# Graph attention and expert layer on one core: the order of TensorE's two kinds of work inside a step of the edge loop

**Trace summary.** How to read it: one execution, slowest core, us unless ns; L and a number is a source line. 1 busy time by engine, 2 the same in 40 slices (tenths; PEclk the granted TensorE clock), 3 DMA queues, 4 the chain that set the end, 5 groups by cost and what they waited for, 6 DMA issues and landing times.

```text
span 2349.6 us, 35174 instructions
## 1 busy us (share of the span) xinstructions
PE 1795.2 (76%) x11014; PEld 1301.0 (55%) x11014; DVE 1081.1 (46%) x2125; ACT 761.2 (32%) x1409; POOL 1260.5 (54%) x1272
## 2 busy tenths in 40 slices
PE   6767679889889898889898887652069999999600
PEld 3334346656656565556565555551048999989500
DVE  3313356656656666656566566244011111111298
ACT  2213243443434433434334433510003433434200
POOL 3324677777777777777777774007741222222210
PEclk9878799999999999999999999755558999999855
DMA  8225688887787877877887876004324254474565
GB/s 206 70 76 152 188 243 239 246 244 228 244 243 230 245 242 233 246 235 236 246 245 233 243 234 142 3 0 118 93 66 142 72 174 125 139 263 142 143 149 128
DMA packets 198377, 419.77 MB, mean 179 GB/s; under 512 B 33711, under 2 KB 104427, under 8 KB 198283
## 3 DMA queue, kind: packets, MB, share of 16 engines
q0 software_dynamic: 82128, 263.38, 37.9%
q1 hardware_dynamic: 84069, 96.12, 14.0%
q10 hardware_dynamic: 32118, 59.54, 9.1%
HBM read 346.45 MB, written 73.27 MB: 179 GB/s over the span
## 4 chain that ended last, share of the span: by engine, by line
PE 32%; POOL 30%; issue 14%; DMA 11%; DVE 6%; SPq 5%; ACT 1%; POOLq 0%; DVEq 0%; ACTq 0%
POOL mem L789 25%; PE psum L1127 8%; PE psum L1138 8%; DMA mem<-sv_table,idx 7%; POOL expert_in L841 4%; PE psum L977 4%; PE psum L938 2%; DMA mem<-results 2%; PE psum L1107 2%; SPq L630 2%; PE psum L1077 2%; PE psum L899 2%; PE psum L933 1%; SPq L632 1%; SPq L634 1%
## 5 line engine op out<-in xcount | busy, mean ns | idle before, releaser
L789 POOL DMA_INDIRECT mem<-sv_table,idx x848 | 915.3, 1079 | 262.8 <-issue 254.0
L977 PE MATMUL psum<-mem 128*120 128x264 f32 x1696 | 435.8, 403 | 3.1 <-DVE mem L1599 3.1
L1234 ACT ACTIVATE mem<-psum 128x1024 f32<-128x1024 f32 x212 | 217.0, 1023 | 559.0 <-PE psum L938 558.5
L938 PE MATMUL psum<-ident,mem 128*128 128x128 f32 x1696 | 237.3, 285 | 144.2 <-DMA mem<-sv_table,idx 144.1
L977 PEld LDWEIGHTS psum<-mem 128*120 128x120 f32 x1696 | 311.5, 193 | 61.5 <-issue 3.5
L933 PE MATMUL psum<-mem 120*128 120x512 bf16 x1272 | 313.7, 383 | 13.5 <-DVE mem L1553 13.5
L938 PEld LDWEIGHTS psum<-ident,mem 128*128 128x128 f32 x1696 | 199.4, 145 | 216.1 <-DMA mem<-sv_table,idx 195.4
L848 POOL DMA_INDIRECT results<-mem,result_row x114 | 110.4, 968 | 363.7 <-DVE mem L2007 340.3
L1589 DVE TENSOR_TENSOR mem<-mem,psum 128x1024 f32<-128x1024 f32 x212 | 244.6, 1216 | 1.8
L1127 PE MATMUL psum<-mem 128*128 128x128 f32 x1824 | 225.8, 277 | 3.9 <-ACT mem L1381 1.7
L1127 PEld LDWEIGHTS psum<-mem 128*128 128x128 f32 x1824 | 215.0, 193 | 6.6 <-issue 3.6
(11 more groups left out here) (209 smaller groups left out, 1876.8 us busy)
## 6 DMA issues: line engine op xcount, KB each, us to landing
mem<-in_w SPq DMA_DIRECT2D x78, 512.0 KB, 5.0
mem<-rel_rows ACTq DMA_DIRECT2D x53, 480.0 KB, 6.4
mem<-expert_in SPq DMA_DIRECT2D x114, 128.5 KB, 2.1
expert_in<-mem ACTq DMA_DIRECT2D x52, 276.5 KB, 7.6
mem<-sv_table,idx POOLq DMA_INDIRECT x848, 4.1
sv_table<-mem SPq DMA_DIRECT2D x53, 240.0 KB, 2.5
mem<-results POOLq DMA_DIRECT2D x12, 840.0 KB, 10.8
d_table<-mem SPq DMA_DIRECT2D x53, 180.0 KB, 2.3
```

The lines of the kernel that those rows point to most:

```text
L789: pool.indirect_dma_start(ring[b][:, j, 0:2 * D], None, sv_table, bass.IndirectOffsetOnAxis(idx[b][:, j:j + 1], 0)).then_inc(gathered[b][c ...
L938: ins = pe.matmul(z[:, kk, j * P:(j + 1) * P], ring[b][:, c * J + j, kk * P:(kk + 1) * P], ident[:, :], is_transpose=True, start=False, st ...
L977: ins = pe.matmul(acc_bank[0:TP, 0:ACC], onehot[:, j, :], ring[b][:, j, D:SLOT], start=(j == 0), stop=(j == TC - 1))
L1234: act.activation(ring[b][:, c * J:(c + 1) * J, 0:D].rearrange("p j (k e) -> p j k e", k=KB), zT[c % 2].rearrange("p k (j e) -> p j k e", j ...
```

**Timings so far.**

| what | value |
| --- | --- |
| time, median of 3 runs | 2352.1 us (2346.84 to 2355.1) |
| the profiled execution | 2351.42 us, span 2349.6 us |
| mean granted TensorE clock | 0.876 |
| busy, share of the span | PE 76%, POOL 54%, DVE 46%, ACT 32% |
| POOL's gathers (L789) | 848, 915.3 us busy, 1079 ns each |
| PE's waits for gathered rows, 400 to 1400 us of the span | 112.1 us, 79 times, at most 3.1 us |

**Reference program.**

```python
def _L0_gnn_ref(feat, Wsrc, bsrc, Wdst, bdst, Wval, bval, attn, src, dst):
    h = (feat - mu) / jnp.sqrt(var + LN_EPS)
    feat_src = (h @ Wsrc.T + bsrc).reshape(N, NUM_HEADS, FEATS_PER_HEAD)
    feat_dst = (h @ Wdst.T + bdst).reshape(N, NUM_HEADS, FEATS_PER_HEAD)
    feat_val = (h @ Wval.T + bval).reshape(N, NUM_HEADS, FEATS_PER_HEAD)
    e = jax.nn.silu(feat_src[src] + feat_dst[dst])
    score = jnp.einsum('ehf,xhf->eh', e, attn)
    smax = jax.ops.segment_max(score, dst, num_segments=N)
    a = jnp.exp(score - smax[dst])
    denom = jax.ops.segment_sum(a, dst, num_segments=N)
    a = a / denom[dst]
    msg = feat_val[src] * a[:, :, None]
    h_upd = jax.ops.segment_sum(msg, dst, num_segments=N)
    h_upd = h_upd.reshape(N, OUT_FEATS) + h
    return jax.nn.silu(h_upd)
...
x = x + _L0_gnn_ref(_layernorm(x, axis=-1), ...)
x = x + _L0_ffn_ref(_layernorm(x, axis=-1)[None], ...)[0]
```

**Patch.** In each of the four chunk turns of a step, PE's `sum_chunk` stands ahead of `turn_chunk` (and of `turn_weights`) rather than behind it. No instruction is added or taken away.

```diff
                     for c in range(CH):
-                        if real:
-                            turn_chunk(i, c, k, n)
-                        if c == 1 and behind:
-                            turn_weights(i - 1, k - 1)
                         if c < CH - 1:
                             if 2 <= k <= TT + 1:
                                 sum_chunk(i - 2, c + 1, k - 2)
                         elif behind:
                             sum_chunk(i - 1, 0, k - 1)
+                        if real:
+                            turn_chunk(i, c, k, n)
+                        if c == 1 and behind:
+                            turn_weights(i - 1, k - 1)
```

**Effect.** New time over old: 1.0318, so slower.

The changed kernel took 2427.66 us (median of 4 runs, 2425.48 to 2428.86), the kernel before 2353.6 us in the same comparison: 1.0318 times as long, 95% interval 1.0294 to 1.0342. That is 74 us slower, above the range of 2308 to 2374 us and on the other side of the forecast.

The account below looks back on a forecast made before the run. The prediction took POOL's gathers as the bound, 22.2 us a tile. Weighing +16 us if the build caught its gather against -48 us if not, with the drain, it took 9 us off: 2343 us, range 2308 to 2374 us.

Parts of the forecast that it names:

- PE is not the bound: In the edge loop POOL sets the pace at 22.2 us a tile, so PE's waits lie off the path.
- the moved sums only shorten a wait off the path: On PE, 1.94 us of sums moves ahead of a transpose that waits up to 3.1 us for rows.
- the silu of 1.02 us comes bare before the scores: The moved sums no longer cover a silu of 1.02 us, so it stands bare before the scores.
- the shift of DVE's work reaches POOL: DVE's first one-hot half and scan come earlier against POOL's gathers: +0.3 us a tile if caught, -0.9 if not.
- the favourable case: DVE's earlier one-hot build does not catch POOL's running gather: -0.9 us a tile, 48 us.
- The unfavourable case: The build catches its gather, 1.1 us for about 0.5, the scan holding about 0.4 less: +0.3 us a tile, 16 us.
- The 1 or 2 us of the drain: At the drain, moving PE's sums ahead was to save 1 or 2 us.
- The strongest other side: Build catches its gather in each tile, scan gains nothing: 53 times 0.6 us, 32 us, 2384 us; slower had chance 0.30.

**Why the prediction was wrong.**

**The main cause.** The change puts the sum that opens a new tile ahead of the last turn of a step, and this sum must wait until DVE has read the last tile out of the one accumulator bank. In one step of the changed kernel 6.0 us lie between the end of PE's transposes of the weights (at 802.38 us) and the start of that sum (at 808.42), since DVE multiplies four messages first. Of PE's work only one sum and one turn, about 4 us, now cover them. PE stands still for 2.1 us in each step, in most steps its granted clock then falls (to 0.54 over the sum that follows, in this one), and the sum takes up to 3.7 us in place of 2.0. The step becomes 23.9 us in 42 of 47 steps, and PE takes the pace from POOL, whose tile took 22.2 us. With DVE's read of the accumulator put ahead of its last two messages, and PE's order left as changed, the kernel took 2336.8 us, against 2427.7 us with the change alone and 2353.7 us before: the wait, with what it brings on, accounts for all of the loss.

**How the loss splits.** With the wait filled by three matmuls of the identity, which leave the sum's start where it was but keep PE at work, the kernel took 2360.0 us. So 68 of the 74 us hang on the clock (66 by the ratios to the kernel before, which took 2351.6 us beside that run). In the changed kernel itself five neighbouring steps had the wait of 2.1 us and a sum of 2.0 us at full clock, and took 22.23 us, the pace of before. The length of the wait about uses up the time that PE had to spare; the clock took the step beyond it. The length is not free for that: the kernel with the filled wait is still 23 us above the one with the accumulator read early, and its steps took 22.4 us on average in place of 21.9. How much of this is the length and how much the gathers, which ran longer in it (1078 ns each against 1063), was not tried.

**That PE is not the bound, and that the moved sums only shorten a wait off the path: this step failed.** It held the moved work against what PE waited for in the kernel before (gathered rows, up to 3.1 us), and left out what the moved work itself waits for, so it put the cost on PE at nothing. The trace of before had the number. One step of its timeline:

```profile
822.69 1.94 PE L977 MATMUL psum<-mem 128*120 128x264 f32 x8
...
824.67 0.17 DVE L1595 TENSOR_SCALAR den<-psum 120x8 f32<-120x8 f32 x1 [0.64 <-PE psum L977]
...
825.11 0.42 DVE L1599 TENSOR_TENSOR mem<-psum,den 120x256 f32<-120x256 f32 x1
...
826.65 1.94 PE L977 MATMUL psum<-mem 128*120 128x264 f32 x8
```

This is the kernel before. The sum at 826.65 is the one that opens the tile, and DVE's read ends at 825.53: 1.1 us to spare, the least in the 45 tiles from 400 to 1400 us (the median is 1.6). From the weights' transposes to this sum PE had two sums and two turns to do; the change leaves one of each, so the start comes 3.96 us earlier (826.65 less 822.69, one sum and one turn). DVE gains only the 0.64 us that it waited for PE. 3.96 less 1.1 less 0.64 is 2.2 us of wait, and 2.08 were measured. No wait was printed in this step because it was just covered. What such a wait costs could be read there too: behind a wait of 1.99 us for gathered rows one sum of that trace took 3.30 us at a granted clock of 0.56.

**That the silu of 1.02 us comes bare before the scores: right, and harmless.** It measured 1.11 us a step. The kernel in which only the sum that opens a tile is moved ahead has it in each tile, beside a wait of 1.4 us for the accumulator, and took 2329.8 us.

**That the shift of DVE's work reaches POOL: right in kind and direction, too large in size, and hidden by the wait.** A gather alone takes 0.95 us. Each longer one was put to the DVE operation that ran as it began, and the excess summed, in us a tile (worked out from the timelines of 400 to 1400 us; the last two rows are the kernels with only the first three sums, and only the fourth, moved ahead):

```
                                     one-hot   one-hot   both    target   all, with the
                                     half 1    half 2    scans   marks    unassigned rest
before                               0.43      0.46      1.13    0.07     2.12
changed                              0.09      0.60      0.97    0.08     1.75
first three sums moved               0.08      0.47      0.86    0.07     1.54
fourth sum only moved                0.08      0.14      1.15    0.07     1.48
```

The prediction left open whether the one-hot build, coming earlier, would catch the gather that had started just before it. It did not: the build began 0.34 us into the gather, which took 0.95 us as if alone. In the changed kernel:

```profile
822.92 0.95 POOL L789 DMA_INDIRECT mem<-sv_table,idx  x1 [0.30 <-issue]
...
823.26 1.16 DVE L1574 TENSOR_TENSOR mem<-iota_bf,rel_col 128x960 f32<-128x960 bf16 x1 [0.26 <-DVE node_x L1609]
```

So half 1 fell from 0.43 to 0.09 us, the favourable case. The trace of before could have settled this: there too a build that begins inside a running gather leaves it short, as here, and of 71 such builds from 400 to 1400 us none came with a gather over 1.1 us.

```profile
815.80 0.95 POOL L789 DMA_INDIRECT mem<-sv_table,idx  x1 [0.31 <-issue]
...
816.13 1.16 DVE L1574 TENSOR_TENSOR mem<-iota_bf,rel_col 128x960 f32<-128x960 bf16 x1 [2.77 <-PE psum L977]
```

In the two kernels that change a part and leave POOL the pace, a tile takes 21.7 and 21.6 us and not 22.2, and the times are 2332.2 and 2329.8 us, 22 and 24 us under before. The forecast put the favourable case at 0.9 us a tile, 48 us; the excess fell by 0.58 and 0.64 us. In one of the two the scans hold their gathers as long as before (1.15 us against 1.13), and there it is the second half of the build that shortens, which the forecast did not price. The unfavourable case was summed loosely: 1.1 less 0.5 less 0.4 is 0.2 us a tile, not 0.3. The 1 or 2 us of the drain cannot be told apart: from the start of the last tile's scores to the end the kernel before took 894 us and the changed one 900 us. In the changed kernel the excess fell too, to 1.75 us, but POOL then stood waiting for PE.

The Trainium skill, SBUF — State Buffer, SBUF: two separate sides, tells of such a lock: a DMA that GpSimd issues has its descriptors written by GpSimd, and a DVE operation in a two-port mode, or one with two SBUF inputs against a GpSimd operation that reads SBUF, keeps GpSimd out until it ends. The traces agree: nearly all gathers begun inside a scan, a one-hot build or a target marking end 0.76 to 0.84 us after it does, and those begun inside the messages (L1589, one input in PSUM) take 0.95 us.

**The strongest other side** was named as the build catching its gather each time, 2384 us. Slower is what came, but by another mechanism, so that the named side was the right one is luck.

**What stays open.** That both halves of the change are harmless alone is measured; how much wait PE can stand without its clock falling is not. The clock kept up over waits of 1.4 us in 46 tiles and fell over waits of 2.1 us in most steps, and not in five, and why not in these is open. The kernel with the accumulator read early is also 17 us under before (interval of the ratio 0.9903 to 0.9956); that this comes from the shorter gathers (a tile's mean is 1063 ns each, against 1084 before) is read from its trace, and was not tried by itself.

**What to carry to other kernels.**

When work is moved ahead on one engine, look up each semaphore that the moved work waits on, and measure in the trace of before how long ahead of its start the releaser ended. A wait that is just covered prints nothing and has no row; if that slack (1.1 us here) is smaller than the move (4.0 us), the difference comes bare. For TensorE such a stand can cost more than its length, as the clock may fall over it (here a step with a stand of 2.1 us took 1.7 us more where the clock fell than where it did not), and an order of another engine (here DVE reading the accumulator before its last messages) can be what makes the same change a gain.

**What the runs showed of the hardware that was not expected.**

- Behind a stand of 2.1 us on PE the granted clock of the following 3.67 us was 0.54; with stands of 1.4 us a tile it was 1.00 over the whole stretch. Three useless wide matmuls a step in the stand gained 68 us.
- Sixteen more transposes a step in PE's loop raised the instruction packets of the whole run from 27 to 87 and came with stands of up to 4 us once in six steps; the six steps were 34 us longer in all. Three wide matmuls a step in their place had 83 packets and 7.4 us of stands. What makes the stands is not shown.
- Of the one-hot builds on DVE that began inside a gather already running on POOL (71 in the kernel before, 82 in the changed one, 400 to 1400 us), none held it until the build's end; gathers that began inside a build nearly all ended about 0.83 us after it.
